# Cross-attention: the tail keys' product as one full tile, mixes in two banks; layer norms by a centring product

## The chip, the cores and the metric

The kernel runs on one core of one Trainium2 chip. The metric is the device time of one execution in microseconds (us). Before the change three executions took 2992.54, 2993.28 and 2995.94 us; the median is 2993.28 us.

The engines are named as in the profile: PE is TensorE (PEld its weight loads), DVE is VectorE, ACT is ScalarE, POOL is GpSimd, SP is SyncE, which issues the DMAs.

## What is computed

A small transformer-like stack on `x`, 128 batches of 32 tokens with 128 features, and a context `ctx_1024` of 128 batches of 257 rows. There are six layers. Each adds to the residual the result of its own function on a layer norm of it:

```python
def _layernorm(x, axis=-1, eps=1e-05):
    m = jnp.mean(x, axis=axis, keepdims=True)
    v = jnp.var(x, axis=axis, keepdims=True)
    return (x - m) / jnp.sqrt(v + eps)
...
    x = x + _L0_xattn_ref(ctx_1024, _layernorm(x, axis=-1), ...)
    x = x + _L0_attn_ref(_layernorm(x, axis=-1), ...)
    x = x + _L0_ffn_ref(_layernorm(x, axis=-1), ...)
    x = x + _L1_xattn_ref(_layernorm(x, axis=-1), ctx_1024, ...)
    x = x + _L1_attn_ref(_layernorm(x, axis=-1), ...)
    x = x + _L1_ffn_ref(_layernorm(x, axis=-1), ...)
```

The first one is a cross-attention with 8 heads of 128 dimensions. The queries come from the 32 tokens of a batch. The keys and values come from the 257 context rows of that batch and, behind them, from its 32 tokens themselves. So a batch has 8 x 32 = 256 query rows over 289 keys: 256 "media" keys and a tail of 33 (the last context row and the 32 tokens). Everything is float32.

## The kernel before

The residual `xT` lies in SBUF as 128 features (partitions) by 4096 tokens. The six stages run one after the other, each with a layer norm at its head and a barrier of all engines behind it.

**Layer norm** (`layer_norm`, lines 85 to 179) goes over 8 chunks of 512 tokens. As the features lie on partitions, means are products with `mean_mat`, a 128x128 matrix of 1/128. For each chunk there are six operations on four engines, handed on by semaphores: PE multiplies `mean_mat` with the chunk (L116); DVE subtracts that mean from the chunk into `centred` in SBUF (L137); ACT squares it (L164); PE multiplies `mean_mat` with the squares (L125), which is the variance; ACT takes Ln of it (L170) and Exp of -0.5 times that (L175), which is 1/sqrt; DVE multiplies `centred` with it (L146, or L149 in the first layer norm, which has one more DVE operation for gamma and beta, L153). Every tile has two buffers. On each engine the operation for chunk c+1 at the head of the chain is issued ahead of those for chunk c, and `centre(c+1)` waits until chunk c-1 is normed, since `centred` has two buffers. In float32 each product is two passes over the array, and each pass is one weight load and one MATMUL row of the profile.

**Cross-attention stream** (`cross_attention_batches`, lines 333 to 718): one software-pipelined step per batch n, 128 steps in all, with a loop body of 8 steps. The orders on the engines are written out by hand, and each engine takes its instructions strictly in that order:

- PE: `scores(n)` (L523), `turn_keys(n+1)` (transposes, L509 and L512), `mix(n-2)` (L543 and L546), then a quarter of the work of a group of four batches (`project` L491 or `output` L500), then `turn_probs(n-1)` (transposes, L532 and L534).
- ACT: `keep_probsT(n-2)` (L593, L594), `keep_keys(n+1)` (L588, L589), the two exponentials of batch n (L599), `normalise(n+2)` (L582).
- DVE: moments of batch n+3 (L636, L647), `normalise_probs(n-1)` (L657), one of L665 and L687 in most steps, `largest(n)` (L674), `keep_mix(n-2)` (L682).
- POOL: `copy_tail(n+2)` (L442), four small operations for the variance of batch n+3 (L449 to L454), `scale(n+2)` (L461), which waits for ACT's `normalise(n+2)` and writes the keys that `turn_keys(n+2)` reads (PE waits for `media_ready`).
- SP loads the context rows of batch n+4.

In `mix` the two halves f of the 256 query columns have a PSUM bank each. Four full products (two key tiles t by two halves f, 128 columns each) are followed by two products of 33 rows each, which read the tail keys: for half 0 from rows 0 to 32 of `tail`, for half 1 from rows 64 to 96, where a second copy of the same 33 keys lies. `probsT_tail` is 97 rows by 128 columns: rows 0 to 32 hold half 0's probabilities, rows 64 to 96 those of half 1. `keep_mix` copies both banks out with one instruction, and `mix(n)` waits until `keep_mix(n-1)` is done.

## Time and profile before

| | us |
|---|---|
| median of three executions | 2993.28 |
| the profiled execution, its own time | 2996.29 |
| its span, first to last instruction | 2994.5 |

The profiled execution is thus 1.8 us longer than its span and 3.0 us longer than the median. Its mean granted TensorE clock is 0.921 of full speed.

A page of the profile gives busy time by engine, the granted clock over time and the costliest groups of instructions. "Windows" give busy time for chosen stretches. "Timeline" lists instructions in order of time; neighbours of the same line are merged (x8 is eight of them, the time is from the first's start to the last's end), and in brackets stands how long the engine was idle before and who released it. One float32 product is two MATMULs (x2); a transpose is one.

### The profile page before, as it was taken

The numbers are of one execution on the slowest core, as the hardware profiler recorded it, in microseconds if no ns is written. First come the engines' busy times: TensorE is split into PE (matmuls) and PEld (weight loads), VectorE is DVE, ScalarE is ACT, GpSimd is POOL, SyncE is SP. The second block draws the span as 40 slices with busy tenths as digits, with TensorE's granted clock in tenths as the row PEclk, the third lists the DMA queues.
The fourth block names the chain that finished last, engine by engine and source line by source line (L and its number), as shares of the span: only waits on it lengthen the run. The fifth ranks groups of instructions, "written<-read, shape, count | busy, mean of one in ns | idle before, by whom it ended". The sixth has DMA issues, their size and how long they took to land. (4 is left out here: it accounts for less than half of the span.)

```text
span 2994.5 us, 83175 instructions
## 1 busy us (share of the span) xinstructions
PE 2578.7 (86%) x32535; PEld 1906.9 (64%) x32535; DVE 1804.9 (60%) x4595; ACT 1214.7 (41%) x3576; POOL 693.2 (23%) x1487
## 2 busy tenths in 40 slices
PE   5999999979999999999999978748887877666658
PEld 3888888843338999999999953325555555323324
DVE  2677777748874444444444435637777777579954
ACT  2677777740003232232222321246666665322236
POOL 0666666610000000000000000032222231056510
PEclk7999999999999999999999997959999899867779
DMA  1111111123000000000000010011111010000000
GB/s 67 33 30 32 30 31 32 30 93 107 1 6 6 9 14 8 14 8 9 13 8 14 7 39 1 8 41 30 31 30 31 29 31 13 7 1 1 0 8 29
DMA packets 86889, 69.59 MB, mean 23 GB/s; under 512 B 5048, under 2 KB 84288, under 8 KB 85568
## 3 DMA queue, kind: packets, MB, share of 16 engines
q1 hardware_dynamic: 86592, 65.27, 7.2%
q8 instruction: 230, 3.77, 0.5%
q14 instruction: 67, 0.55, 0.1%
HBM read 56.87 MB, written 8.26 MB: 22 GB/s over the span
## 5 line engine op out<-in xcount | busy, mean ns | idle before, releaser
L981 ACT COPY a_v_sb<-banks 128x512 f32<-128x512 f32 x256 | 169.1, 661 | 546.3 <-PE banks L908 546.3
L997 DVE SCALAR_TENSOR_TENSOR a_q_sb<-banks,a_ks_sb 128x512 f32<-128x512 f32 x256 | 177.0, 692 | 266.7 <-PE banks L908 266.7
L908 PE MATMUL banks<-a_xnc_sb,xT_sb 128*64 128x128 f32 x4096 | 269.2, 274 | 6.7 <-DMA a_xnc_sb<-a_xn 6.7
L908 PE MATMUL banks<-a_xnc_sb,a_wv_sb 128*64 128x128 f32 x4096 | 268.2, 273 | 0.0
L951 PE MATMUL banks<-a_out_sb,a_wo_sb 64*128 64x128 f32 x4096 | 261.2, 278 | 0.9 <-DVE a_xc_sb L1018 0.9
L951 PEld LDWEIGHTS banks<-a_out_sb,a_wo_sb 64*128 64x128 f32 x4096 | 238.1, 188 | 9.2 <-DVE a_out_sb L1007 1.0
L908 PEld LDWEIGHTS banks<-a_xnc_sb,xT_sb 128*64 128x64 f32 x4096 | 232.9, 137 | 9.4 <-issue 7.7
L908 PEld LDWEIGHTS banks<-a_xnc_sb,a_wv_sb 128*64 128x64 f32 x4096 | 233.4, 137 | 0.3 <-DVE a_out_sb L1007 0.3
L1087 POOL COPY e_share_sb<-e_weight_sb 128x32 f32<-128x32 f32 (+1 forms) x8 | 1.6, 211 | 999.2 <-SPq L1042 931.6
L785 PE MATMUL banks<-a_xn_sb,a_wk_sb 128*64 128x512 f32 x1024 | 221.8, 596 | 2.4 <-PEq L96 2.4
L802 DVE SCALAR_TENSOR_TENSOR a_acc_sb<-banks,a_acc_sb 128x512 f32<-128x512 f32 x248 | 171.6, 692 | 41.3 <-PE banks L785 41.3
L986 ACT ACTIVATE a_norm_sb<-banks,eps 128x8 f32<-128x8 f32 x256 | 68.6, 268 | 293.5 <-PE banks L942 293.5
L1003 DVE RECIPROCAL a_rnorm_sb<-a_norm_sb 128x8 f32<-128x8 f32 x256 | 50.8, 198 | 216.1 <-ACT a_norm_sb L986 216.1
L1896 POOL TENSOR_TENSOR r_spread_sb<-r_kT_sb,r_own_head_sb 128x512 f32<-128x512 f32 x128 | 142.9, 1151 | 143.9 <-PE banks L1928 81.1
L785 PEld LDWEIGHTS banks<-a_xn_sb,a_wk_sb 128*64 128x64 f32 x1024 | 80.4, 138 | 144.5 <-issue 144.5
L461 POOL TENSOR_TENSOR x_keys_sb<-x_xhat_sb,x_g_row_sb 128x256 f32<-128x256 f32 x128 | 143.2, 1119 | 105.0 <-ACT x_xhat_sb L582 68.2
L942 PE MATMUL banks<-a_v_sb,a_q_sb 64*64 64x65 f32 x8192 | 150.3, 221 | 16.6 <-issue 12.8
L1007 DVE TENSOR_TENSOR a_out_sb<-banks,a_rnorm_sb 128x512 f32<-128x512 f32 x256 | 163.0, 642 | 0.0
L942 PEld LDWEIGHTS banks<-a_v_sb,a_q_sb 64*64 64x64 f32 x8192 | 132.3, 134 | 34.4 <-DVE a_q_sb L997 16.2
L523 PE MATMUL banks<-x_keysT_sb,x_query_sb 128*128 128x289 f32 x512 | 147.1, 410 | 1.5 <-DVE x_query_sb L665 0.9
L682 DVE COPY x_out_sb<-banks 128x256 f32<-128x256 f32 x128 | 54.3, 425 | 146.8 <-PE banks L546 146.8
L543 PE MATMUL banks<-x_probsT_sb,x_keys_sb 128*128 128x128 f32 x1024 | 135.8, 276 | 1.7 <-ACT x_probsT_tail_sb L594 1.7
(286 smaller groups left out, 5434.5 us busy)
## 6 DMA issues: line engine op xcount, KB each, us to landing
x_raw_sb<-ctx SPq DMA_DIRECT2D x128, 128.0 KB, 2.1
s_raw_sb<-ctx SPq DMA_DIRECT2D x128, 86.0 KB
s_raw_sb<-ctx SPq DMA_DIRECT2D x128, 42.5 KB
a_wo_sb<-a_wo SPq DMA_DIRECT2D x2, 2048.0 KB, 31.7
xT_sb<-xT SPq DMA_DIRECT2D x1, 2048.0 KB, 7.6
a_wk_sb<-a_wk SPq DMA_DIRECT2D x1, 2048.0 KB, 8.8
a_x<-xT_sb SPq DMA_DIRECT2D x1, 2048.0 KB, 13.3
a_xn<-a_xn_sb SPq DMA_DIRECT2D x1, 2048.0 KB, 7.9
```

Of the source, the lines that this page charges most:

```text
L461: pool.tensor_tensor(keys[k][:, :, :], xhat[k % 2][:, :, :], g_row[:, :].unsqueeze(1).to_broadcast([P, 2, D]), ALU.mult).then_inc(media_re ...
L523: pe.matmul(score_bank[f], q[:, f * P:(f + 1) * P], keysT[k % 2][:, score_cols[f]], start=True, stop=True).then_inc(scores_ready, 1)
L543: pe.matmul(mix_bank[f], keys[k][:, t, :], probsT[:, t, f * P:(f + 1) * P], start=(t == 0), stop=False)
L785: last = pe.matmul(banks[h % 4][r * LD:(r + 1) * LD, :], wk[:, h * LD:(h + 1) * LD], xn[:, r * LROWS + b * CH:r * LROWS + (b + 1) * CH], s ...
L802: dve.scalar_tensor_tensor(mine[:, :], banks[h % 4][:, :], 0.0, mine[:, :], ALU.max, ALU.add).then_inc(k_added, 1)
L908: last = pe.matmul(bank[r * LD:(r + 1) * LD, i * LN:(i + 1) * LN], w[:, h * LD:(h + 1) * LD], xnc[k][:, r, :], start=True, stop=True)
L942: last = pe.matmul(banks[at + r][a * LH:(a + 1) * LH, m * (LH + 1):(m + 1) * (LH + 1)], q[rows, n, :], v[rows, n, :], start=True, stop=True)
L951: last = pe.matmul(y_bank[a][:, 0:LN], wo[rows, j, :], out[k][rows, j, :], start=(j == 0), stop=(j == LH - 1))
L981: act.copy(v[:, :, g * HB:(g + 1) * HB], v_bank[g % 2][:, :].rearrange("p (h n) -> p n h", n=LN)).then_inc(v_kept, 1)
L997: dve.scalar_tensor_tensor(q[:, :, g * HB:(g + 1) * HB], q_bank[g % 2][:, :].rearrange("p (h n) -> p n h", n=LN), 0.0, sums, ALU.max, ALU. ...
L1007: dve.tensor_tensor(out[k][:, :, :].rearrange("p j (r s) -> p r j s", r=2)[:, :, :, 4 * g:4 * g + 4], pair_view(first_bank[g % 3])[:, :, : ...
L1896: pool.tensor_tensor(spread[q % 2][:, j, :, :], k, m, ALU.mult).then_inc(spread_ready, 1)
```

## The change

In the stream, `mix` becomes three products per batch in one PSUM bank, each with all 256 query columns: key tile 0, key tile 1, and the tail. The tail's product now reads all 97 rows of `tail`, and `probsT_tail` has grown to 97 rows by 256 columns, block diagonal: rows 0 to 32 with columns 0 to 127, rows 64 to 96 with columns 128 to 255, zeros elsewhere (one memset ahead of the loop). ACT fills it with two copies of 33 rows each instead of one of 97. Batches alternate between banks 6 and 7, and `mix(n)` waits for `keep_mix(n-2)` only. `keep_mix` copies 256 neighbouring columns of one bank.

In the layer norms the mean product and DVE's subtraction give way to one product with `centre_mat`, the identity less 1/128 everywhere, which yields the centred chunk directly in PSUM. The squares and the last multiplication read it there. The centred chunks rotate through four banks and the variances through the other four; PE issues three centring products at the start and then, behind each variance product, the one for the chunk three further on, which waits until the chunk four before it is normed. All loops over the 8 chunks are unrolled. `centre_mat` (64 KB) is one more load at the kernel's start.

```diff
-        centred = sb("centred", [P, 2, CH])
...
+    centred, var = core.banks[0:4], core.banks[4:8]
...
+            def centre(c):
+                if c >= 4:
+                    pe.wait_ge(normed, done + c - 3)
+                pe.matmul(centred[c % 4][:, :], core.centre_mat[:, :], src[:, c * CH:(c + 1) * CH],
+                          start=True, stop=True).then_inc(centred_ready, 1)
+
+            for c in range(3):
+                centre(c)
+            for c in range(NCH):
                 pe.wait_ge(square_ready, done + c + 1)
-                if inside(c - 2, NCH):
-                    pe.wait_ge(log_ready, done + c - 1)
-                pe.matmul(banks[2 + u][:, :], core.mean_mat[:, :], square[:, u, :],
+                if c >= 4:
+                    pe.wait_ge(log_ready, done + c - 3)
+                pe.matmul(var[c % 4][:, :], core.mean_mat[:, :], square[c % 2][:, :],
                           start=True, stop=True).then_inc(var_ready, 1)
-
-            mean(0, 0)
-            run_steps(pe, step, NCH, 2)
+                if c + 3 < NCH:
+                    centre(c + 3)
...
+            act.preload_act_table_set(LN_EXP_SET)
+            squares(0)
+            for c in range(NCH):
+                if c + 1 < NCH:
+                    squares(c + 1)
+                act.wait_ge(var_ready, done + c + 1)
+                act.activation(logvar[c % 2][:, :], var[c % 4][:, :], ACT.Ln, bias=core.eps_col(eps),
+                               scale=var_scale).then_inc(log_ready, 1)
+                act.wait_ge(log_ready, done + c + 1)
+                if c >= 2:
+                    act.wait_ge(normed, done + c - 1)
+                act.activation(rstd[c % 2][:, :], logvar[c % 2][:, :], ACT.Exp, scale=-0.5).then_inc(rstd_ready, 1)
...
-                dve.tensor_tensor(centred[:, u, :], src[:, bass.ds(c * CH, CH)], banks[u][:, :],
-                                  ALU.subtract).then_inc(centred_ready, 1)
...
+                    dve.tensor_tensor(out, centred[c % 4][:, :], rstd[c % 2][:, :], ALU.mult).then_inc(normed, 1)
...
+            sp.dma_start(core.centre_mat[:, :], core.d["centre_mat"]).then_inc(loaded, 16)
...
-        probsT_tail = sb("probsT_tail", [XPAIR, P])
+        probsT_tail = sb("probsT_tail", [XPAIR, CALL])
...
-        mix_bank = [banks[6][:, 0:P], banks[7][:, 0:P]]
-        both_mixes = core.all_banks[:, 6:8, 0:P]
+        mix_bank = [banks[6][:, 0:CALL], banks[7][:, 0:CALL]]
...
-                if inside(n - 1, B):
-                    pe.wait_ge(mix_kept, n)
+                if inside(n - 2, B):
+                    pe.wait_ge(mix_kept, n - 1)
                 for t in range(2):
-                    for f in range(2):
-                        pe.matmul(mix_bank[f], keys[k][:, t, :], probsT[:, t, f * P:(f + 1) * P],
-                                  start=(t == 0), stop=False)
-                for f, rows in enumerate((low, high)):
-                    last = pe.matmul(mix_bank[f], tail[k % R][rows, :], probsT_tail[rows, :], start=False, stop=True)
-                last.then_inc(mix_ready, 1)
+                    pe.matmul(mix_bank[k % 2], keys[k][:, t, :], probsT[:, t, :], start=(t == 0), stop=False)
+                pe.matmul(mix_bank[k % 2], tail[k % R][:, :], probsT_tail[:, :],
+                          start=False, stop=True).then_inc(mix_ready, 1)
...
-                act.copy(probsT_tail[:, :], pT_tail[k % 2]).then_inc(probsT_ready, 1)
+                for f, rows in enumerate((low, high)):
+                    last = act.copy(probsT_tail[rows, f * P:(f + 1) * P], pT_tail[k % 2][rows, :])
+                last.then_inc(probsT_ready, 1)
...
-                dve.tensor_copy(o, both_mixes).then_inc(mix_kept, 1)
+                dve.tensor_copy(o, mix_bank[k % 2]).then_inc(mix_kept, 1)
```

## Rows read from the trace of the kernel before

**Rows 1.** The page: span and instructions; busy time and share by engine.

```profile
span 2994.5 us, 83175 instructions
...
PE 2578.7 (86%) x32535; PEld 1906.9 (64%) x32535; DVE 1804.9 (60%) x4595; ACT 1214.7 (41%) x3576; POOL 693.2 (23%) x1487
```

**Rows 2.** Windows: stretch, length, each engine's busy us (instructions), granted clock, DMA.

```profile
98.00:620.00 522.00, 521.61 (x3919) 457.21 (x3917) 367.45 (x1184) 372.00 (x1228) 345.24 (x970) 1.00 0.10 30
639.00:659.00 20.00, 12.19 (x26) 4.14 (x24) 7.32 (x11) 10.59 (x18) 0.00 (x0) 0.99 0.43 173
659.00:667.00 8.00, 3.19 (x6) 0.83 (x6) 2.77 (x4) 3.68 (x6) 0.00 (x0) 0.56 0.00 0
```

**Rows 3.** Timeline, one step of the stream: start, us, engine, line, what.

```profile
302.13 0.39 PE L512 MATMUL banks<-ident_sb,x_keys_sb 128*128 128x128 f32 x2
...
302.35 1.06 PE L543 MATMUL banks<-x_probsT_sb,x_keys_sb 128*128 128x128 f32 x8
...
302.55 0.37 ACT L588 COPY x_keysT_sb<-banks 128x256 f32<-128x256 f32 x1 [0.56 <-PE banks L512]
...
303.34 0.49 PE L546 MATMUL banks<-x_probsT_tail_sb,x_tail_sb 33*128 33x128 f32 x4
...
303.76 1.16 PE L491 MATMUL banks<-x_tailT_sb,x_qk_w_sb 128*128 x8
...
303.88 0.42 DVE L682 COPY x_out_sb<-banks 128x256 f32<-128x256 f32 x1 [1.20 <-PE banks L546]
...
304.96 0.73 DVE L657 TENSOR_TENSOR x_probs_sb<-x_probs_sb,x_rtotal_sb 128x578 f32<-128x578 f32 x1
...
305.05 1.23 POOL L461 TENSOR_TENSOR x_keys_sb<-x_xhat_sb,x_g_row_sb 128x256 f32<-128x256 f32 x1 [0.82 <-ACT x_xhat_sb L582]
...
305.30 1.14 PE L523 MATMUL banks<-x_keysT_sb,x_query_sb 128*128 128x289 f32 x4
...
306.39 0.28 PE L512 MATMUL banks<-ident_sb,x_keys_sb 128*128 128x128 f32 x1
```

**Rows 4.** Timeline, two early steps of the stream, PE at L512.

```profile
93.44 0.44 PE L512 MATMUL banks<-ident_sb,x_keys_sb 128*128 128x128 f32 x2 [0.72 <-POOL x_keys_sb L461]
...
97.69 0.44 PE L512 MATMUL banks<-ident_sb,x_keys_sb 128*128 128x128 f32 x2 [0.72 <-POOL x_keys_sb L461]
```

**Rows 5.** Timeline, a step in which POOL starts ahead of DVE.

```profile
296.54 0.73 POOL L461 TENSOR_TENSOR x_keys_sb<-x_xhat_sb,x_g_row_sb 128x256 f32<-128x256 f32 x1 [0.82 <-ACT x_xhat_sb L582]
...
296.59 1.29 DVE L657 TENSOR_TENSOR x_probs_sb<-x_probs_sb,x_rtotal_sb 128x578 f32<-128x578 f32 x1
...
297.88 0.38 PE L512 MATMUL banks<-ident_sb,x_keys_sb 128*128 128x128 f32 x2
```

**Rows 6.** Groups, L461 in the stream: busy us, mean ns | idle before, releasers.

```profile
L461 POOL TENSOR_TENSOR x_keys_sb<-x_xhat_sb,x_g_row_sb 128x256 f32<-128x256 f32 x122 | 137.6, 1128 | 98.2 <-ACT x_xhat_sb L582 61.5 <-POOL x_shift_sb L454 36.7
```

**Rows 7.** Timeline, the stream's end: ACT's tail copy and the product behind it.

```profile
623.94 0.27 ACT L594 COPY x_probsT_tail_sb<-banks 97x128 f32<-97x128 f32 x1
...
624.26 0.94 PE L543 MATMUL banks<-x_probsT_sb,x_keys_sb 128*128 128x128 f32 x6 [0.84 <-ACT x_probsT_tail_sb L594]
```

**Rows 8.** Timeline, start of the second layer norm.

```profile
638.49 1.54 PE L125 MATMUL banks<-a_ln_square,mean_mat_sb 128*128 128x512 f32 x2
...
639.87 1.02 PE L116 MATMUL banks<-xT_sb,mean_mat_sb 128*128 128x512 f32 x2
...
640.07 0.69 ACT L170 ACTIVATE a_ln_logvar<-banks,eps 128x512 f32<-128x512 f32 x1
...
640.79 0.63 ACT L175 ACTIVATE a_ln_rstd<-a_ln_logvar 128x512 f32<-128x512 f32 x1
```

**Rows 9.** Tiles of two layer norms: the last multiplication, first and last start.

```profile
L149 DVE TENSOR_TENSOR x_tailT_sb<-x_ln_centred,x_ln_rstd x8: 692/693/693, 17.2 to 43.0; 128x512 f32<-128x512 f32 x4, 128x512 f32 x4
...
L146 DVE TENSOR_TENSOR a_xn_sb<-a_ln_centred,a_ln_rstd x8: 692/693/694, 641.4 to 665.3; 128x512 f32<-128x512 f32 x4, 128x512 f32 x4
```

**Rows 10.** Timeline, the first loads.

```profile
1.21 0.42 SPq L191 DMA_DIRECT2D mean_mat_sb<-mean_mat  x1
```

More of the change, by code:

```diff
@@ L98, in sb @@
             return ctx.enter_context(nc.sbuf_tensor(f"{tag}_{name}", shape, F32))
-        centred = sb("centred", [P, 2, CH])
-        square = sb("square", [P, 2, CH])
-        logvar = sb("logvar", [P, 2, CH])
-        rstd = sb("rstd", [P, 2, CH])
+        square = [sb(f"square{u}", [P, CH]) for u in range(2)]
+        logvar = [sb(f"logvar{u}", [P, CH]) for u in range(2)]
+        rstd = [sb(f"rstd{u}", [P, CH]) for u in range(2)]
         block = ctx.enter_context(nc.Block())
@@ L112, in _ @@
         def _(pe):
-            def mean(c, u):
-                if inside(c - 2, NCH):
-                    pe.wait_ge(centred_ready, done + c - 1)
-                pe.matmul(banks[u][:, :], core.mean_mat[:, :], src[:, bass.ds(c * CH, CH)],
-                          start=True, stop=True).then_inc(mean_ready, 1)
-            def step(c, u):
-                if inside(c + 1, NCH):
-                    mean(c + 1, 1 - u)
+            def centre(c):
[3 more added lines that the diff above has]
+                          start=True, stop=True).then_inc(centred_ready, 1)
@@ L131, in _ @@
         @block.vector
         def _(dve):
-            def centre(c, u):
-                dve.wait_ge(mean_ready, done + c + 1)
-                if inside(c - 2, NCH):
-                    dve.wait_ge(normed, done + c - 1)
-                dve.tensor_tensor(centred[:, u, :], src[:, bass.ds(c * CH, CH)], banks[u][:, :],
-                                  ALU.subtract).then_inc(centred_ready, 1)
-            def step(c, u):
-                if inside(c + 1, NCH):
-                    centre(c + 1, 1 - u)
+            for c in range(NCH):
@@ L153, in step @@
                     dve.tensor_scalar(out, out, gamma, beta, ALU.mult, ALU.add)
-            centre(0, 0)
-            run_steps(dve, step, NCH, 2)
-        @block.scalar
-        def _(act):
-            def squares(c, u):
-                act.wait_ge(centred_ready, done + c + 1)
-                if inside(c - 2, NCH):
-                    act.wait_ge(var_ready, done + c - 1)
-                act.activation(square[:, u, :], centred[:, u, :], ACT.Square).then_inc(square_ready, 1)
-            def step(c, u):
-                if inside(c + 1, NCH):
-                    squares(c + 1, 1 - u)
-                act.wait_ge(var_ready, done + c + 1)
-                act.activation(logvar[:, u, :], banks[2 + u][:, :], ACT.Ln, bias=core.eps_col(eps),
-                               scale=var_scale).then_inc(log_ready, 1)
-                act.wait_ge(log_ready, done + c + 1)
-                if inside(c - 2, NCH):
-                    act.wait_ge(normed, done + c - 1)
-                act.activation(rstd[:, u, :], logvar[:, u, :], ACT.Exp, scale=-0.5).then_inc(rstd_ready, 1)
-            act.preload_act_table_set(LN_EXP_SET)
-            squares(0, 0)
-            run_steps(act, step, NCH, 2)
 def load_residual(core):
@@ L623, in _ @@
                 dve.memset(probs[k][:, XKEYS:XM + 2 * S], 0.0)
+            dve.memset(probsT_tail[:, :], 0.0)
             dve.memset(minus_half[:, :], -0.5)
@@ L680, in keep_mix @@
                     dve.wait_ge(y_ready, group(n - XG, k))
-                o = out[k // XG][:, k % XG, :, :].rearrange("p h i -> p (h i)").rearrange("p (f c) -> p f c", f=2)
-                dve.tensor_copy(o, both_mixes).then_inc(mix_kept, 1)
+                o = out[k // XG][:, k % XG, :, :].rearrange("p h i -> p (h i)")
+                dve.tensor_copy(o, mix_bank[k % 2]).then_inc(mix_kept, 1)
             def add_output(g):
@@ L2347, in lay_out @@
         "mean_mat": np.full((P, P), 1.0 / D, np.float32),
+        "centre_mat": (np.eye(P) - 1.0 / D).astype(np.float32),
         "g_media_rows": c(np.broadcast_to(i["L0_xattn_gamma_media"], (P, D))),
```

25 lines of the change are left out of this document (15 added, 10 removed).

## The prediction

> **What bounds the kernel now.** I read four views in this order. The page first: span 2994.5 us, PE busy 86% of it, no other engine over 60% [rows 1]. An average over six different stages tells little, so next come the windows of the places that the change touches. In the stream (98 to 620 us) PE is busy 521.6 of 522 us at full clock. In a layer norm (639 to 659) it is busy 12.2 of 20, and no engine more: that is a chain of hand-overs, not a full engine [rows 2].
>
> Third, the timeline of one stream step, to see whether the full PE is also what sets the step's length. From L512 to L512 (302.13 to 306.39) it lasts 4.26 us, and PE's own work fills it [rows 3]. But there is a second loop of the same length, and the reader should follow it in [rows 3]: mix starts at 302.35 and its last pass ends at 303.83 (303.34 + 0.49); DVE's `keep_mix` starts at 303.88; after its moments DVE starts `normalise_probs` (L657) at 304.96 and ends at 305.69; POOL's `scale` (L461), which started at 305.05, ends at 306.28, 0.59 after L657; PE's key transposes (L512) start at 306.39, and mix follows them. L461 took 1.23 us there. Where it starts ahead of L657 (296.54 against 296.59) it takes 0.73, and L657 takes 1.29 instead of 0.73 [rows 5]. So the two exclude each other, and in most steps POOL waits until DVE is done.
>
> The proof that this second loop binds by itself is [rows 4]: in the early steps, where PE has no output products yet, PE stands idle for 0.72 us before L512, waiting for L461, and the step still takes 4.25 us (93.44 to 97.69). So less work on PE alone buys nothing in such a step; only what shortens the loop does.
>
> Fourth, a layer norm's timeline, and the tile view that gives first and last multiplication. Between these lie seven chunk intervals: 25.8 us in the first layer norm, 23.9 in the second [rows 9], 23.8 to 23.9 in the other four, of which the second is the pattern. That is 3.4 us per chunk.
>
> **Stream, PE's side.** A pass of 128 columns in a run costs s with 8s + 0.165 = 1.06, so 0.112 us, where 0.165 is what a lone pass (0.28) lasts beyond its interval. The scores' passes of 289 columns cost (1.14 - 0.165)/4 = 0.244. In between, 256 columns give 0.112 + 128/161 x 0.132 = 0.217 [rows 3]. The old mix is 8 passes, then 4 of 33 rows, two of them side by side. From the mix's start (302.35) to the start of the next product (303.76) are 1.41 us. The next run of 8 passes takes 1.16 rather than 8 x 0.112 + 0.165 = 1.06, so a switch back to full products costs another 0.10. The new mix is 6 passes of 256 columns: 1.30 us, no switch. PE gains 1.51 - 1.30 = 0.21 us a step. No row shows a product of 97 rows with 256 columns; the transposes with 97 columns run like full ones, and I take it at a full pass. Its bounds are 0.11 (as a pass of 128) and 0.24 (as one of 289).
>
> The Trainium skill (TensorEngine Tiling (Array Packing), Key Properties) states that changing the tiling mode drains TensorE and that row tiles work in parallel. The second speaks against this change, since the full tile gives up the parallel halves: by it alone the old tail would cost PE 2 x 0.11 and the new one 0.43, the mix's main part would gain 0.03, and 128 steps would be 23 us longer. The first turns that round, and the trace agrees with it: from the last L543 pass to the first L546 pass are 303.34 - (302.35 + 7 x 0.112) = 0.21 us [rows 3], where a plain interval is 0.11; four such switches, 0.40, make the gain of 0.21.
>
> **Stream, the loop's side.** The loop counts the end of the last pass of the mix. New: 302.35 + 5 x 0.217 + (0.217 + 0.165) = 303.82, against 303.83. So the loop gains only some 0.01 to 0.02 us; everything behind it (keep_mix with the same 256 columns, 0.42; L657; L461; L512) stays. With two banks `mix` needs not wait for the previous `keep_mix`, but that one ended at 304.30 and the next mix starts at 306.6: nothing. In steps in which POOL starts first, L461 ends 0.5 us early, the loop doesn't bind, and PE's 0.21 is real. Their share follows from L461's mean of 1.128 us over 122 calls [rows 6]: with short ones of 0.73 and long ones of 1.23 to 1.31, say 1.26, it is (1.26 - 1.128)/0.53 = one in four, 32 of 128. Sum: 32 x 0.21 + 96 x 0.015 = **8 us**. In the step of [rows 5] POOL is ahead by only 0.05 us, and up to 0.02 of that go. If the order flips there, that step is bound by the loop, and it has its L657 late: 2.96 us behind its L512 (297.88 - 4.25 = 293.63) against 2.83 in [rows 3]. It would grow by 0.12 instead of gaining 0.21; with one such step in eight (an estimate: half of the quarter) that is 16 x 0.33 = 5 us less, and the stream gains 3 us. Upper end: PE alone binds, 128 x 0.21 = 27 us.
>
> **Stream, ACT.** The second copy of 33 rows costs at most what L594 does, 0.27 us [rows 7]. ACT was free at 301.99 (0.56 idle before 302.55), the hand-over to PE takes 0.05 (624.21 to 624.26), and mix starts at 302.35: 0.31 us of cover [rows 3, 7]. Where the loop binds, PE and so ACT's copies come 0.2 earlier and the cover is larger. Cost nothing; without cover, 0.27 x 32 = 9 us. The one memset lies ahead of the loop, under 1 us.
>
> **Layer norms.** From [rows 8]: a product of 512 columns takes 1.02 us from start to result, which with the 0.165 from above is 0.43 per pass and 0.86 per product; Ln to Exp is 0.72, Exp 0.63, and the multiplication 0.69 [rows 9]; each hand-over 0.03. ACT has three operations, 1.8 us per chunk; PE two products, 1.7. The tightest new chain is the wait of `centre(c+3)` for chunk c-1: multiplication of c-1 ends, centre(c+3) 0.86, var(c+1) 1.02, Ln and Exp 1.35, multiplication 0.69, and four hand-overs 0.1: 4.0 us, and this covers two chunks; a restart of an idle PE adds 0.1. So 2.0 to 2.05 us per chunk in the middle. At the head, chunk 1 comes 1.8 behind chunk 0 (no wait); two loops of 4.1 lead to chunk 5; the last two have no centring ahead of them: chunk 6 comes ACT's three operations later (1.75), chunk 7 only its Ln and Exp (1.3). First to last multiplication: 1.8 + 8.2 + 3.05 = **13.0 us**. The first multiplication comes later than before, as var(0) now stands behind a third centring product (0.85 at full clock, 1.7 at half; I take 1.0). Saved: 25.8 + 23.9 x 5 = 145.3, less 6 x 13.0 and 6 x 1.0 = **61 us**. Squares and multiplications now read PSUM; Ln, which did so before, takes 0.69 where Exp from SBUF takes 0.63 [rows 8], so I add 0.06 to the squares, which stand off the chain, and nothing to DVE. DVE's subtraction goes from the chain and nothing takes its place. Bounds: 2.4 us per chunk gives 45 us, 1.85 (ACT's own three) 69.
>
> All this is at full clock. Granted clock is 0.99 in 639 to 659 and 0.56 from 659 to 667 [rows 2]: PE, 61% busy before, falls to the lower level (1.2 GHz) near the layer norm's end. The new one is over at about 656 (641.4 + 1.0 + 13.0 + 0.7) and keeps PE some 80% busy (1.7 of 2.05). I expect it to run at full clock but for its first 4 us, and the next stage's first microseconds may come back to full clock as well (up to 2 us each, not in the sum).
>
> **Load.** SP issues one more load ahead of `xT`: 0.4 us to 0.5 [rows 10].
>
> **Sum.** 61 + 8 - 0.5 = 68.5 us. The profiled execution (2996.3) goes to 2927.8; it lay 3.0 us above the median, so the median goes to 2924.8, say **2925 us**.
>
> **Rivals.** (A) PE alone sets the step: the stream gains 27 instead of 8. For it: PE is 100% busy. Against: [rows 4]. It gives 2906. (B) The clock stays at the lower level inside the layer norms: four passes of 0.86 are 3.4 us a chunk, today's interval, so they save nothing: 2986. For it: it is low at their end today; against: with PE idle 39% of the time it was at full clock for 20 us [rows 2]. (C) The lock turns against the stream (POOL never ahead): 3 us or less there, with layer norms at the low end (45): 2946. (D) Slower than before: ACT's two small copies hold up mix in every step. It decides from the point at which the two copies end 0.31 us later than today; the layer norms' 61 us are outweighed only when each step grows by (61 + 6)/128 = 0.52 us, so a second copy of 0.8 us or more. Nothing in the rows, where L594 takes 0.27, speaks for that: 3000 and above. (E) That the change doesn't do what it says: both sums are exact rewritings, so this could only be that the centring doesn't run ahead; then the layer norms gain just DVE's step, 0.7 us a chunk: 6 x 8 x 0.7 = 34 us, 2952.
>
> **How the numbers follow.** Forecast 0.60 (2916 to 2936), A 0.16, C 0.12, E 0.06, B 0.04, D 0.02. The range 2902 to 2946 takes in A and C and leaves out B, D and E. A measurement here can tell about 0.2%, 6 us. Faster 0.97, within 0.2% 0.01, slower 0.02.
>
> **What would show it.** The multiplications of a layer norm 2.0 to 2.1 us apart, first to last 13 us, with PE at full clock. In the stream a pass of 256 columns every 0.217 us, PE idle some 0.2 us before L512 in three steps of four, waiting for L461; steps of 4.24 and 4.05 us; `keep_mix` still 0.42. Wrong would be: steps of 4.05 throughout (A), L543 waiting for L594 (D), a granted clock of 0.5 inside a layer norm (B).

## The result, and the profile after

| | before | changed |
|---|---|---|
| median of four executions | 2994.61 us | 2927.20 us |
| lowest and highest | 2992.54, 2996.47 | 2924.90, 2930.71 |
| profiled execution: its time, its span | 2996.29, 2994.5 | 2928.32, 2926.5 |

The changed kernel takes 0.9769 of the time before (95% interval 0.9756 to 0.9783), 67 us less. The forecast was 2925.

The page of the changed kernel:

```profile
span 2926.5 us, 81409 instructions
...
PE 2560.6 (87%) x31767; PEld 1898.7 (65%) x31767; DVE 1769.6 (60%) x4548; ACT 1243.4 (42%) x3704; POOL 692.5 (24%) x1487
```

Beside [rows 1]: PE has 768 MATMULs less, six per batch, and is as full as before. The page's shares tell nothing about where 68 us of span went. The stages do, each measured in the timelines from its first product to its last operation:

| stretch, us | before | changed | difference |
|---|---|---|---|
| start to the first product | 10.75 | 11.29 | +0.5 |
| six layer norms together | 189.1 | 127.4 | -61.7 |
| cross-attention behind its layer norm | 591.7 | 589.4 | -2.4 |
| rotary attention behind its layer norm | 255.8 | 251.7 | -4.0 |
| all the rest | 1947.2 | 1946.8 | -0.4 |

The fourth row is not the change's. In the profiles of the runs below, whatever they hold, the rotary attention took 249.2 to 253.9 us and the slot attention 643.6 to 655.4; the two with the layer norms of before took 250.0 (e4) and 251.9 (e2) in the rotary attention, so the 255.8 of the one profile of before was the longest of all. So about 62 us came from the layer norms, and hardly more than 2 from the stream.

**The layer norms.** Counted one by one, a chunk had seven operations on three engines (PE two, DVE two, ACT three), and now has six. The tile view of the last multiplication, as in [rows 9]: first and last start.

```profile
L159 DVE TENSOR_TENSOR x_tailT_sb<-banks,x_ln_rstd x8: 691/692/692, 18.2 to 31.2; 128x512 f32<-128x512 f32 x8
...
L156 DVE TENSOR_TENSOR a_xn_sb<-banks,a_ln_rstd x8: 690/692/693, 628.1 to 641.2; 128x512 f32<-128x512 f32 x8
```

From first to last it is 13.0 and 13.1 us instead of 25.8 and 23.9. The first multiplication comes later, by 5.0 us over the six (44.8 us from the first product instead of 39.7). The timeline of the second layer norm shows what ties the chunks now:

```profile
632.23 0.69 DVE L156 TENSOR_TENSOR a_xn_sb<-banks,a_ln_rstd 128x512 f32<-128x512 f32 x1 [1.73 <-ACT a_ln_rstd L148]
...
632.98 1.12 PE L115 MATMUL banks<-xT_sb,centre_mat_sb 128*128 128x512 f32 x2 [0.44 <-DVE a_xn_sb L156]
...
633.83 0.58 ACT L135 ACTIVATE a_ln_square<-banks 128x512 f32<-128x512 f32 x1
633.94 1.02 PE L124 MATMUL banks<-a_ln_square,mean_mat_sb 128*128 128x512 f32 x2
...
635.00 0.69 ACT L143 ACTIVATE a_ln_logvar<-banks,eps 128x512 f32<-128x512 f32 x1 [0.59 <-PE banks L124]
...
635.72 0.63 ACT L148 ACTIVATE a_ln_rstd<-a_ln_logvar 128x512 f32<-128x512 f32 x1
...
636.38 0.69 DVE L156 TENSOR_TENSOR a_xn_sb<-banks,a_ln_rstd 128x512 f32<-128x512 f32 x1 [1.73 <-ACT a_ln_rstd L148]
```

A multiplication ends at 632.92; the centring product that waited for it starts at 632.98, after 0.44 us in which PE stood idle; behind it in PE's order comes the variance product (633.94), then Ln (635.00, ACT idle 0.59 before), Exp, and the multiplication at 636.38. That is 4.15 us from multiplication to multiplication, and two chunks lie in it (the one between, at 633.95, isn't shown). So the multiplications are 1.7 and 2.4 us apart in turn, not 2.0 to 2.1 each as the prediction's signs had it. TensorE's granted clock (windows, as in [rows 2]):

```profile
628.00:641.20 13.20, 10.04 (x21) 3.31 (x20) 4.89 (x8) 11.72 (x21) 0.00 (x0) 1.00 0.44 180
```

The squares take 0.58 us from PSUM.

**The stream.** The step that answers to [rows 3]:

```profile
293.41 0.44 PE L496 MATMUL banks<-ident_sb,x_keys_sb 128*128 128x128 f32 x2
...
293.68 1.03 PE L526 MATMUL banks<-x_probsT_sb,x_keys_sb 128*128 128x256 f32 x4
...
294.55 0.60 PE L527 MATMUL banks<-x_probsT_tail_sb,x_tail_sb 97*128 97x256 f32 x2
...
294.98 1.05 PE L475 MATMUL banks<-x_tailT_sb,x_qk_w_sb 128*128 x8
...
295.18 0.42 DVE L666 COPY x_out_sb<-banks 128x256 f32<-128x256 f32 x1 [1.09 <-PE banks L527]
...
296.26 0.73 DVE L641 TENSOR_TENSOR x_probs_sb<-x_probs_sb,x_rtotal_sb 128x578 f32<-128x578 f32 x1
296.29 1.29 POOL L445 TENSOR_TENSOR x_keys_sb<-x_xhat_sb,x_g_row_sb 128x256 f32<-128x256 f32 x1 [0.92 <-POOL x_shift_sb L438]
...
297.10 0.53 ACT L576 COPY x_probsT_tail_sb<-banks 33x128 f32<-33x128 f32 x2
...
297.63 0.20 PEld L496 LDWEIGHTS banks<-ident_sb,x_keys_sb 128*128 128x128 f32 x2 [0.32 <-POOL x_keys_sb L445]
```

The mix's four main passes and its two tail passes start at 293.68 and 294.55 and the next products at 294.98: 1.30 us for six passes, with none of the 0.1 us that the intervals around the 33-row products had on top. But the mix's last pass ends at 295.15, 1.47 us behind its start, where it was 1.48 before. DVE starts `keep_mix` (L666) at 295.18 and L641, which is L657 of before, at 296.26; POOL's `scale` (L445) waits for it and ends at 297.58; the weight load of PE's key transposes (L496) starts at 297.63. The step lasts 4.23 us, and PE spends the time that it saved in waiting. The waits in the stream (us in total, times, longest):

```profile
PEld banks L496 <- POOL x_keys_sb L445: 30.6, 90, 0.6
...
PEld banks L526 <- issue: 3.0, 14, 0.3
```

The steps by their place in the loop of eight, mean of the 14 or 15 middle rounds, from key transposes to key transposes:

| place | 0 | 1 | 2 | 3 | 4 | 5 | 6 | 7 | mean |
|---|---|---|---|---|---|---|---|---|---|
| before, us | 4.253 | 4.258 | 4.255 | 4.252 | 4.262 | 4.257 | 4.256 | 4.263 | 4.257 |
| changed, us | 4.279 | 4.235 | 4.372 | 4.226 | 4.227 | 4.228 | 4.249 | 4.105 | 4.239 |

Place 7 is the one in which POOL starts far ahead of DVE (0.5 us); it gained 0.16. In place 0 POOL now leads too (by 0.11 us or more in all 14 rounds), and the step is no shorter for it; the runs below say why. Place 2 is that of [rows 5], in which POOL was ahead by 0.05 us. In the changed kernel it starts 0.02 to 0.03 us ahead and yet has to wait:

```profile
283.56 1.34 POOL L445 TENSOR_TENSOR x_keys_sb<-x_xhat_sb,x_g_row_sb 128x256 f32<-128x256 f32 x1 [1.00 <-ACT x_xhat_sb L563]
283.58 0.73 DVE L641 TENSOR_TENSOR x_probs_sb<-x_probs_sb,x_rtotal_sb 128x578 f32<-128x578 f32 x1
...
284.95 0.20 PEld L496 LDWEIGHTS banks<-ident_sb,x_keys_sb 128*128 128x128 f32 x2 [0.46 <-POOL x_keys_sb L445]
```

L445 takes 1.34 us instead of 0.73, and the step is 0.12 us longer than before, in all 14 middle rounds of this profile.

### The profile page after: what moved, and what is told of

It reads as the page before. It is cut to its first block and busy times, and to the rows that moved or that the text cites. A ratio compares the mean times of both kernels' runs of the same rounds, so it can differ in the third digit from the quotient of the medians.

```text
span 2926.5 us, 81409 instructions
## 1 busy us (share of the span) xinstructions
PE 2560.6 (87%) x31767; PEld 1898.7 (65%) x31767; DVE 1769.6 (60%) x4548; ACT 1243.4 (42%) x3704; POOL 692.5 (24%) x1487
## 5 line engine op out<-in xcount | busy, mean ns | idle before, releaser
L769 PEld LDWEIGHTS banks<-a_xn_sb,a_wk_sb 128*64 128x64 f32 x1024 | 88.5, 138 | 135.6 <-issue 135.6
L445 POOL TENSOR_TENSOR x_keys_sb<-x_xhat_sb,x_g_row_sb 128x256 f32<-128x256 f32 x128 | 142.0, 1110 | 125.1 <-ACT x_xhat_sb L563 79.4
L666 DVE COPY x_out_sb<-banks 128x256 f32<-128x256 f32 x128 | 54.3, 425 | 148.7 <-PE banks L527 148.7
L526 PE MATMUL banks<-x_probsT_sb,x_keys_sb 128*128 128x256 f32 x512 | 134.7, 386 | 2.4 <-ACT x_probsT_tail_sb L576 2.2
## 6 DMA issues: line engine op xcount, KB each, us to landing
x_raw_sb<-ctx SPq DMA_DIRECT2D x128, 128.0 KB, 2.1
```

Source lines behind the costliest of these rows:

```text
L445: pool.tensor_tensor(keys[k][:, :, :], xhat[k % 2][:, :, :], g_row[:, :].unsqueeze(1).to_broadcast([P, 2, D]), ALU.mult).then_inc(media_re ...
L526: pe.matmul(mix_bank[k % 2], keys[k][:, t, :], probsT[:, t, :], start=(t == 0), stop=False)
L769: last = pe.matmul(banks[h % 4][r * LD:(r + 1) * LD, :], wk[:, h * LD:(h + 1) * LD], xn[:, r * LROWS + b * CH:r * LROWS + (b + 1) * CH], s ...
```

## The experiments

The theory has two halves. In the layer norms, buffers and look-ahead make the gain, and not DVE's missing operation. In the stream, the loop mix, `keep_mix`, `normalise_probs`, POOL's `scale`, key transposes sets the step, and PE's 0.21 us is real but has nowhere to show. The rivals are that the centring product itself brings the gain, and that PE alone sets the step. The unrolled loops are a third rival for the layer norms, and no run takes them apart: every variant below is unrolled. The trace of before bounds them. In its second layer norm the intervals are 3.42 us at the least and up to 3.76, and the excess over 3.42 adds up to 1.1 us of the 10.8 that a layer norm gained from first to last; so, as an estimate, about that much can be the loop's.

The runs went to four other chips, on which the kernel before had medians of 2996 to 3002 us. A few microseconds between the medians of two runs therefore say little, and the readings rest on the steps and stages of the traces.

**Each part alone.** First the changed kernel with the cross-attention stream of before (`cross_attention_batches` put back whole).

> The changed kernel with the stream of before: only the layer norms and the extra load are changed. If the parts are independent, as the two traces say (layer norms 62 us shorter, the load 0.5 longer), it takes 2933 us, 61 to 62 below before, and 3 to 6 above the changed kernel. Rival: the stream part has given much of the gain (27 us by PE's passes alone); then it takes 2950 or more.

Measured 2936.9 us (0.9793 of before, 0.9766 to 0.9820), 4 more than expected, on a chip on which the kernel before took 3002.0. Its six layer norms take 125.4 us, its stream step 4.258. Then the kernel before with the changed stream alone:

> The kernel before with only the stream changed. Theory (the loop mix, keep_mix, normalise_probs, POOL's scale, key transposes binds): a step goes from 4.257 to 4.239 us, so 2 to 3 us less: 2991 to 2992. Rival (PE alone binds): 27 us less, 2967.

Measured 2995.0 us, 0.9983 of before (0.9971 to 0.9996); kernels before on that chip spread over 15 us, so the step says more: 4.226 us against 4.257, 4 us over 128 steps, where the profile of the whole change has 2.3. The parts add up, and the 27 us of the rival are not there.

**DVE's share of the loop taken out.** `normalise_probs` moves from ahead of `largest` to behind it:

```diff
-                if inside(n - 1, B):
-                    normalise_probs(n - 1, (k - 1) % U)
...
                 if inside(n, B):
                     largest(n, k)
+                if inside(n - 1, B):
+                    normalise_probs(n - 1, (k - 1) % U)
```

> The changed kernel; DVE does normalise_probs behind largest instead of ahead of it, so that it no longer stands between keep_mix and POOL's scale. Theory (that loop binds the stream): POOL's scale takes 0.73 us in every step, PE no longer waits for it, and the step goes to PE's own work plus what ACT's two small copies hold up mix, 4.10 to 4.14 us against 4.239: 12 to 18 us less, 2909 to 2915. Rival (PE alone binds, and is already done with its gain): no change, 2927.

Measured 2913.3 us, 14 less than the changed kernel; the stream alone takes 573.9 us instead of 589.4. A step of its timeline:

```profile
275.33 0.38 PE L496 MATMUL banks<-ident_sb,x_keys_sb 128*128 128x128 f32 x2
...
275.80 0.75 DVE L641 TENSOR_TENSOR x_probs_sb<-x_probs_sb,x_rtotal_sb 128x578 f32<-128x578 f32 x1
...
278.24 0.27 PE L518 MATMUL banks<-ident_sb,x_probs_sb 128*97 128x128 f32 x1
...
279.03 0.53 ACT L576 COPY x_probsT_tail_sb<-banks 33x128 f32<-33x128 f32 x2
...
279.43 0.38 PE L496 MATMUL banks<-ident_sb,x_keys_sb 128*128 128x128 f32 x2
```

L641 now runs at 275.80, early in the step, and POOL's L445 at 278.24 takes 0.72 us, as it does in all 128 steps. From L496 to L496 are 4.10 us (4.267 only in place 0). Nothing else in the kernel had changed, so the loop was the bound, except in place 0, which this edit leaves as it was. The same edit on the kernel before:

> The kernel before with the same reorder on DVE and nothing else. Theory: in the kernel before PE's own work is as long as the loop (4.25 us), so freeing the loop brings at most 0.005 us a step: 2993 to 2994, no change. The gain of PE's cheaper mix and the reorder only pay together. Rival (the lock between DVE and POOL costs by itself): 12 us or more less, as in the other kernel.

Measured 2996.4 us, 0.9986 (0.9974 to 0.9999); its step is 4.2525 us in every place, against 4.257. POOL takes 0.73 us in every step there too, and PE waits for nobody from 98 to 600 us, so this is PE's own work and nothing else. The lock by itself cost the kernel before 0.005 us a step.

**ACT's second small copy.** On top of the reorder, PE waits for the tail copies only ahead of the tail's product:

```diff
-                pe.wait_ge(probsT_ready, 2 * n + 2)
+                pe.wait_ge(probsT_ready, 2 * n + 1)
...
+                pe.wait_ge(probsT_ready, 2 * n + 2)
                 pe.matmul(mix_bank[k % 2], tail[k % R][:, :], probsT_tail[:, :],
```

> As e3_late_norm, and PE waits for ACT's first copy only ahead of the mix's two main products, and for the two small tail copies only ahead of the tail's product. In e3 a step takes 4.103 us, where PE's own work is 4.05. Theory (the second small copy, which starts only when the first has ended, holds up mix by 0.05 us now that PE no longer waits for POOL): the step goes to 4.05, 7 us less than e3, and to 2906. Rival (PE's work is 4.10 and ACT is covered): no change against e3, 2913.

Measured 2900.0 us (2898.1 to 2902.5), 13 below e3 where 7 were expected; 10.6 of them are the stream's (563.3 us instead of 573.9):

```profile
270.93 0.38 PE L496 MATMUL banks<-ident_sb,x_keys_sb 128*128 128x128 f32 x2
...
274.57 0.53 ACT L577 COPY x_probsT_tail_sb<-banks 33x128 f32<-33x128 f32 x2
...
274.97 0.38 PE L496 MATMUL banks<-ident_sb,x_keys_sb 128*128 128x128 f32 x2
```

The two copies (274.57, together 0.53 us) end at 275.10, 0.13 us behind the start of the next L496 at 274.97, and the mix's two main products no longer wait for them. Steps are 4.041 us in all eight places: place 0, too, has lost its extra 0.16 us. Against the kernel before with the same reorder that is 4.2525 - 4.041 = 0.21 us, PE's gain as worked out in the prediction.

**What PE's 0.21 us consists of.** Same kernel, with mix in two halves again, all products of full height:

```diff
                 for t in range(2):
-                    pe.matmul(mix_bank[k % 2], keys[k][:, t, :], probsT[:, t, :], start=(t == 0), stop=False)
+                    for f in range(2):
+                        pe.matmul(mix_bank[f], keys[k][:, t, :], probsT[:, t, f * P:(f + 1) * P],
+                                  start=(t == 0), stop=False)
...
-                pe.matmul(mix_bank[k % 2], tail[k % R][:, :], probsT_tail[:, :],
-                          start=False, stop=True).then_inc(mix_ready, 1)
+                for f in range(2):
+                    last = pe.matmul(mix_bank[f], tail[k % R][:, :], probsT_tail[:, f * P:(f + 1) * P],
+                                     start=False, stop=True)
+                last.then_inc(mix_ready, 1)
```

> As e5_late_split, in which PE alone sets the step (4.041 us), but mix in two halves of 128 columns again, with a bank each and one keep_mix over both: six products of 128 columns, all of full height (the tail's two read all 97 rows of the block diagonal). So it has no row tiles and no merged columns. Theory (PE's 0.21 us a step are the switches to and from the 33-row products, four of 0.1, less what the full height costs; merging two products of 128 columns into one of 256 brings only 0.007 us a pass): 12 passes of 0.112 are 1.34 instead of 1.30 us, a step of 4.08 to 4.09, 5 to 6 us more than e5: 2906. Rival (it is the merging and the halved number of instructions that pay): a step of 4.15 or more, 2914 and above.

Measured 2908.0 us (2904.8 to 2912.2), and the step is 4.0825 in every place:

```profile
271.25 0.60 PE L517 MATMUL banks<-ident_sb,x_probs_sb 128*128 128x128 f32 x4
...
273.10 1.06 PE L528 MATMUL banks<-x_probsT_sb,x_keys_sb 128*128 128x128 f32 x8
...
273.99 0.61 PE L532 MATMUL banks<-x_probsT_tail_sb,x_tail_sb 97*128 97x128 f32 x4
...
275.33 0.60 PE L517 MATMUL banks<-ident_sb,x_probs_sb 128*128 128x128 f32 x4
```

From L528 to L532 are 0.89 us for 8 passes, and the tail's four passes follow without a gap: every interval there is 0.110 to 0.113 us. So 0.17 of the 0.21 us come of leaving the 33-row products, net of what the full height costs, and 0.04 are the merged columns. In the step of [rows 3] four intervals are long: 0.205 us into the 33-row products, 0.207 between their first pair of passes and the second, 0.202 out of them, and 0.213 behind the first full pass. The Trainium skill (TensorEngine Tiling (Array Packing), Key Properties) states that a change of the tiling mode drains TensorE. The trace agrees in the first and the third; the other two are not at a change of mode, and the prediction counted them as switches too. Why they are long is open, but all four go with the 33-row products, and together they outweigh the parallel row tiles for products of 128 columns.

**The race in place 2.** The changed kernel once more:

> The changed kernel once more, on the same chip as the two others: 2927 within 6 us, and its order of POOL and DVE in the stream's third step of eight (k = 2) the same as in its first profile, or, as POOL starts there only some 0.03 us ahead of or behind DVE, turned in some of the 16 rounds of the loop. Then these steps take 4.10 instead of 4.37 us.

Measured 2928.4 us. In place 2, 7 of the 14 middle rounds have POOL winning, 7 not:

```profile
216.46 0.72 POOL L445 TENSOR_TENSOR x_keys_sb<-x_xhat_sb,x_g_row_sb 128x256 f32<-128x256 f32 x1 [1.02 <-ACT x_xhat_sb L563]
216.50 1.31 DVE L641 TENSOR_TENSOR x_probs_sb<-x_probs_sb,x_rtotal_sb 128x578 f32<-128x578 f32 x1
...
283.69 1.34 POOL L445 TENSOR_TENSOR x_keys_sb<-x_xhat_sb,x_g_row_sb 128x256 f32<-128x256 f32 x1 [1.02 <-ACT x_xhat_sb L563]
283.72 0.73 DVE L641 TENSOR_TENSOR x_probs_sb<-x_probs_sb,x_rtotal_sb 128x578 f32<-128x578 f32 x1
```

In the first round shown POOL starts 0.035 us ahead of DVE, takes 0.72 us, and DVE's L641 1.31; in the second it starts 0.028 us ahead and takes 1.34, and L641 has its usual 0.73. The steps last 4.096 and 4.372 us.

**The layer norm with less look-ahead.** The changed kernel, two chunks ahead instead of three:

```diff
-            for c in range(3):
+            for c in range(2):
                 centre(c)
...
-                if c + 3 < NCH:
-                    centre(c + 3)
+                if c + 2 < NCH:
+                    centre(c + 2)
```

> The changed kernel with centring products issued two chunks ahead instead of three; the four banks stay. Theory (the layer norm's chain is multiplication of chunk c-1, centring of c+3, variance of c+1, Ln, Exp, multiplication of c+1, 4.0 us for two chunks): the wait moves to a chunk further back and goes from the chain, so ACT's three operations bind, 1.8 us a chunk, first to last multiplication 12.6 instead of 13.1 us, and the first multiplication comes 0.85 us earlier: 6 x 1.3 = 8 us less, 2919. Rival (a deeper look-ahead is what brings the gain): slower than the changed kernel.

Measured 2910.1 us (2904.6 to 2916.9), and the six layer norms take 115.4 us instead of 127.4:

```profile
L156 DVE TENSOR_TENSOR a_xn_sb<-banks,a_ln_rstd x8: 691/692/693, 625.0 to 637.0; 128x512 f32<-128x512 f32 x8
```

First to last is 12.0 us here, 11.7 to 12.0 in the six, and the first multiplications come 4.5 us sooner in all than in the changed kernel (40.3 us from the first product instead of 44.8). The chain through the wait for an earlier chunk was real, and one step less of look-ahead with the same banks removes it. The 12 us in the layer norms are more than the 8 expected, as most intervals are 1.72 us and not 1.8, and the last 1.33; the rest of the 17 us between the two medians isn't in them, and may be spread between executions and chips.

**Two banks instead of four.** Twice, as the first variant was ill chosen. The centred chunks rotate through two banks:

```diff
-                if c >= 4:
-                    pe.wait_ge(normed, done + c - 3)
-                pe.matmul(centred[c % 4][:, :], core.centre_mat[:, :], src[:, c * CH:(c + 1) * CH],
+                if c >= 2:
+                    pe.wait_ge(normed, done + c - 1)
+                pe.matmul(centred[c % 2][:, :], core.centre_mat[:, :], src[:, c * CH:(c + 1) * CH],
```

(with two centring products at the start, `centre(c + 2)` behind each variance product, and `centred[c % 2]` wherever it is read.)

> The changed kernel with two banks for the centred chunks instead of four; the centring product of chunk c+2 thus waits until chunk c is normed. Theory (before, the chain was subtraction, squares, Ln, Exp, multiplication, 3.4 us a chunk, because two buffers tie the centring of c+1 to the multiplication of c-1 and ACT does the squares of c+1 ahead of Ln of c; so the gain is the additional buffers'): the chain becomes multiplication, centring product 1.1, squares 0.54, Ln 0.70, Exp 0.63, multiplication 0.69, with hand-overs 3.8 us a chunk, first to last multiplication 24 to 26 us; nearly all of the 62 us is lost, 2990 to 3010. Rival (the gain is the operation that DVE no longer does): at most 8 us more than the changed kernel, 2935.

Measured 3049.5 us, ratio 1.0176 (1.0152 to 1.0200), slower than either theory said. Its timeline:

```profile
663.05 0.69 DVE L156 TENSOR_TENSOR a_xn_sb<-banks,a_ln_rstd 128x512 f32<-128x512 f32 x1 [4.91 <-ACT a_ln_rstd L148]
663.80 0.30 PEld L115 LDWEIGHTS banks<-xT_sb,centre_mat_sb 128*128 128x128 f32 x2 [3.40 <-DVE a_xn_sb L156]
...
664.94 1.91 PE L124 MATMUL banks<-a_ln_square,mean_mat_sb 128*128 128x512 f32 x2
...
666.89 0.69 ACT L143 ACTIVATE a_ln_logvar<-banks,eps 128x512 f32<-128x512 f32 x1 [1.11 <-PE banks L124]
```

The multiplication at 663.05 releases the centring product at 663.80, and the variance product at 664.94 stands behind that in PE's order, so multiplication, centring, variance, Ln, Exp form a chain per chunk. The expectation had left that out. The granted clock was 0.67 over 650 to 681 us, so part of these products ran at the lower level. The second variant issues `centre(c + 1)` behind the variance product of chunk c (from c = 1 on), so that no variance product stands behind a wait:

> The changed kernel with two banks for the centred chunks, and the centring product of chunk c+1 issued behind the variance product of c, so that no variance product stands behind a centring product that waits. Theory: e7's 4.7 to 5 us a chunk had, besides two buffers, PE's order in it; without that the chain is multiplication of c-1, centring product of c+1 1.1, squares 0.54, Ln of c 0.70, Exp 0.63, multiplication 0.69, hand-overs 0.1: 3.8 us a chunk, first to last multiplication 24 to 26 us, total 2990 to 3005: a centring product with two buffers is no better than the subtraction before. Rival (the centring product as such shortens the chain against before): below 3.4 us a chunk, under 2980.

Measured 2983.9 us, with 24.0 us from first to last multiplication in all six layer norms, no better than before the change (23.8 to 25.8). The chain as expected, at full clock:

```profile
643.68 0.69 DVE L156 TENSOR_TENSOR a_xn_sb<-banks,a_ln_rstd 128x512 f32<-128x512 f32 x1 [3.09 <-ACT a_ln_rstd L148]
644.43 0.30 PEld L115 LDWEIGHTS banks<-xT_sb,centre_mat_sb 128*128 128x128 f32 x2 [1.67 <-DVE a_xn_sb L156]
...
645.59 0.60 ACT L135 ACTIVATE a_ln_square<-banks 128x512 f32<-128x512 f32 x1 [1.94 <-PE banks L115]
646.09 0.68 ACT L143 ACTIVATE a_ln_logvar<-banks,eps 128x512 f32<-128x512 f32 x1
...
646.80 0.63 ACT L148 ACTIVATE a_ln_rstd<-a_ln_logvar 128x512 f32<-128x512 f32 x1
647.46 0.69 DVE L156 TENSOR_TENSOR a_xn_sb<-banks,a_ln_rstd 128x512 f32<-128x512 f32 x1 [3.09 <-ACT a_ln_rstd L148]
```

Multiplication at 643.68, centring product 644.43, squares 645.59, Ln 646.09, Exp 646.80, multiplication 647.46: 3.78 us a chunk. With two buffers the centring product is no shorter a way than mean product and subtraction, whose intervals were 3.42 to 3.76 (the 3.4 of the prediction is the average with a short last one of 2.28). The total still fell below the expected range. Against the profile of before, the six layer norms gave 5.3 us (183.8 instead of 189.1, mostly by earlier first multiplications) and the changed stream 2.2, but 3.9 lie in the rotary attention, which no edit touches.

**Four buffers with the old operations.** Mean product and DVE's subtraction as before, centred chunks in four SBUF buffers, three mean products ahead:

```diff
+        centred = [sb(f"centred{u}", [P, CH]) for u in range(4)]
...
+            def subtract(c):
+                dve.wait_ge(mean_ready, done + c + 1)
+                if c >= 4:
+                    dve.wait_ge(normed, done + c - 3)
+                dve.tensor_tensor(centred[c % 4][:, :], src[:, c * CH:(c + 1) * CH], mean_bank[c % 4][:, :],
+                                  ALU.subtract).then_inc(centred_ready, 1)
...
+            subtract(0)
+            subtract(1)
             for c in range(NCH):
+                if c + 2 < NCH:
+                    subtract(c + 2)
                 dve.wait_ge(rstd_ready, done + c + 1)
```

> The changed kernel with the mean product and DVE's subtraction of before, but with four buffers for the centred chunks in SBUF, four banks for the means and three mean products ahead. Theory (the gain is buffers and look-ahead): ACT's three operations bind, first to last multiplication 12.6 to 13.5 us, total within 6 us of the changed kernel's, 2921 to 2933. Rival (the subtraction on DVE costs its 0.69 us a chunk): 6 x 8 x 0.7 = 33 us more, 2960.

Measured 2920.0 us (2915.5 to 2924.4), 7 below the changed kernel, and six layer norms of 120.7 us together:

```profile
L169 DVE TENSOR_TENSOR a_xn_sb<-a_ln_centred,a_ln_rstd x8: 692/693/694, 630.0 to 641.9; 128x512 f32<-128x512 f32 x8
```

DVE does 0.69 us more per chunk and the layer norm is no longer than the changed one for it. The rival falls: the whole gain is to be had without the centring product, by buffers and look-ahead alone. Against e6 the six layer norms are 5 us longer (120.7 against 115.4). That is the most that the removed operation can be worth by itself: only 1.2 of the 5 us lie between first and last multiplication, and the other 4 ahead of the first, where this run also has three products ahead of the first variance and e6 two. Runs with the changed kernel's very layer norms differ by up to 2.7 us (125.3 to 128.0).

**All three edits together** on the changed kernel (reorder, split wait, two ahead):

> The changed kernel with the three edits that the earlier runs point to: normalise_probs behind largest, the split wait ahead of the tail's product, and centring products two chunks ahead. The stream and the layer norms share nothing, so the gains add: 27 us (e5 against the changed kernel) and some 11 (layer norms of 19.2 instead of 21.2 us): 2887 to 2893. If one of them spoils the other, 2900 or more.

Measured 2878.9 us (2876.0 to 2882.2), 0.9601 of before (0.9584 to 0.9618) and 48 us below the changed kernel. Stream steps are 4.041 us, the layer norms 113.4 us together. That is more than the sum, and the surplus has its place: the experts' stage behind the third layer norm took 113.2 us instead of 120.6. The first 16 us behind that layer norm, of the changed kernel and of this one (windows: stretch, length, busy time and instructions by engine, granted clock, DMA):

```profile
1762.50:1778.50 16.00, 13.73 (x32) 3.12 (x32) 0.77 (x4) 3.78 (x6) 0.00 (x0) 0.50 0.00 0
```

```profile
1728.00:1744.00 16.00, 10.94 (x48) 3.38 (x48) 1.60 (x9) 5.42 (x8) 0.00 (x0) 1.00 0.00 0
```

PE did 48 of its MATMULs there instead of 32, at a granted clock of 1.00 instead of 0.50. Nobody had aimed at this, and the shorter layer norm is not enough to explain it: e6 has the same one (11.7 us from first to last there), and behind it

```profile
1755.00:1771.00 16.00, 13.27 (x33) 3.21 (x34) 0.96 (x5) 4.06 (x6) 0.00 (x0) 0.57 0.00 0
```

and a stage of 119.4 us. What brought the full clock back in e9 stays open.

## Why the prediction was right, and where not

The total was right within 2.2 us, but the stream's term was too large, and the profiled pair hid that by chance: 8 us forecast for the stream against 2.4, while the rotary attention differed by 4.0 us for no reason that lies in the change. Of the 5.7 us by which the stream's term was too large, 4.4 are place 2, where POOL lost the race.

- **What bounds.** Right. The step is bound by the loop through DVE and POOL as much as by PE: shown by e3 and e4. [rows 4] had been the telling ones.
- **Stream, PE's side.** Right: 0.21 us forecast, 0.21 measured (e5 against e4), a pass of 256 columns 0.216 us (0.217 forecast), the 97-row product a full pass. Of its "four such switches" only two are changes of mode; the 0.40 us are there, but why the other two intervals are long is open.
- **Stream, the loop's side.** This is the step that failed. Right was that the end of the mix moves by only 0.01 to 0.02 us. Wrong was "PE's 0.21 is real" for a full quarter of the steps. Of the two places in which POOL led, place 7 gained 0.16 us (the transposes had to start from an idle PE, 0.05 us), and place 2 flipped to the loop, with 0.12 us more, exactly the price that the prediction had put beside as an alternative worth 5 us. It should have been the main case: in the seven profiles with the changed stream and the old order on DVE, POOL lost place 2 in 79 of 98 rounds. Place 0 lost 0.03 us. With these the stream came to 2.3 us, near the 3 us of the alternative.
- **Stream, ACT.** "Cost nothing" held only in steps that the loop binds. The second copy took 0.26 us, just under its bound of 0.27, and started only when the first had ended. Once PE alone set the step it would have cost: e3 to e5 took 0.08 us off the mean step, 0.06 in the ordinary places. Place 0 paid for it in the changed kernel already: POOL led there, and yet the step took 4.27 us in 13 of 14 rounds, as in e3 (4.267), which has no loop to wait for. In e5, where the main products don't wait for the small copies, it is 4.041.
- **Layer norms.** Right in mechanism and size: 13.0 us forecast from first to last multiplication, 13.0 and 13.1 measured; the period of the chain 4.1 forecast, 4.15 measured; the later first multiplications 6 forecast, 5.0 measured; 61 us forecast in all, 61.7 measured. The chunks alternate between 1.7 and 2.4 us rather than coming every 2.0 to 2.1. The 0.06 us that I added to the squares for reading PSUM was wrong in sign: 0.58 us against 0.63 from SBUF. They stand off the chain. The gain doesn't need the missing subtraction: e8 has it back and is no slower.
- **Clock.** Full in the layer norms behind their first microseconds, as forecast (1.00 from 628 to 641.2, 0.75 from 621.3 to 628); rival B is out.
- **Load.** 0.5 us forecast, 0.5 measured in this pair; over all profiles the first product comes at 10.75 to 11.04 us without the load and at 11.15 to 11.80 with it.
- **Rivals.** A (PE alone) fell by e2, which showed 4 us instead of 27. D (ACT holds up mix in every step) is out. C's lock did turn against the stream in place 2, but the layer norms kept their 61 us. E (no look-ahead) is what e7 and e10 built, and it takes away more than E had priced: 34 us of gain in the layer norms were to remain, and 5.3 did in e10.

## What to carry to other kernels

When one engine is full, look for steps in which it has less to do: if they are no shorter, a second loop is as long, and cheaper work on the full engine pays only once that loop is opened. In a pipeline of small hand-overs, count what ties chunk c to chunk c-1 (buffers, and each engine's order) before counting operations: here two banks more, with the look-ahead that they allow, were worth 57 us (2983.9 against 2927.2) and the removed operation 5 at most, and looking one chunk less far ahead was faster still. A lead of some hundredths of a microsecond in a race between two engines should be priced as lost, as it was here in 79 of 98 rounds.

## What was not expected of the hardware

- Who gets the way in a conflict of DVE and POOL isn't simply who starts first. In place 2 of the nine profiles whose stream has the order of before (before, changed, e1, e2, e6, e7, e8, e10, e11; 14 middle rounds each, 126 in all) POOL always started first, but won only 47 rounds, with leads of 0.033 to 0.121 us (0.051 to 0.058 with the stream of before), and lost 79, with leads of 0.026 to 0.032. The Trainium skill (SBUF — State Buffer, SBUF: two separate sides) calls the shared port pair an exclusive lock that goes to whoever starts first and is held for the whole instruction. The traces agree on the holding (the loser's 0.73 us become 1.29 to 1.34), and, by the start times that the profile gives, add some 0.03 us to the start.
- Four 33-row passes between full ones cost PE four intervals that are 0.1 us too long, two at the changes and two one interval later. By e12, without them and with the tail's passes no longer side by side, the step was 0.17 us shorter.
- Two ACT copies with different first partitions (0 and 64) don't overlap: the second starts 0.01 us after the first's end, where copies that both start at partition 0 overlap by 0.1 us (L593 and L594 before). That the first partition is what matters is inferred; no run varies it alone.
- In place 0, the first step behind the loop's back edge, PE's weight load for the mix came 0.2 to 0.3 us late 14 times in the changed kernel, with no other engine to blame (the second line of the waits above), and as often in e3, where ACT's copies end at the same point of every step. Before the change, with PE never waiting in the full stream, there was nothing of it, and none in e5. I take it that a PE which waits at a semaphore loses its lead over the back edge; that is inferred from the place, and no run tests it.
